# Recurrence of a memory layer: far slopes gathered by TensorE for six steps, border copies by ScalarE

### What is the reference?

```python
def step(M, kv):
    k_t, v_t = kv
    v_pred = jnp.einsum('bf,bfd->bd', k_t, M)
    surprise = jnp.linalg.norm(v_t - v_pred, axis=-1, keepdims=True)
    delta = k_t[:, :, None] * v_t[:, None, :]
    M = M + eta_c[None, :, None] * surprise[:, :, None] * delta
    return (_ln2(M), None)      # (M - mean) / sqrt(var + 1e-5) over (f, d)
M, _ = jax.lax.scan(step, M0, (kT, vT))   # M is 64 x 128 for each sequence
mem_out = jnp.einsum('btf,bfd->btd', q, M)
```

### Which lines change?

The slope rows of steps 8 to 15 ("far") are no longer turned by VectorE at steps 0 to 5. VectorE writes the six w of the four sequences as small diagonal matrices `w_diag` (4 x 4 for each step), in two instructions at steps 3 and 5; TensorE accumulates in bank 7 the far slopes as they were, the linear slopes of the border and the six products of a diagonal with the table's far cells, 80 columns each; ScalarE copies the sum back into the far slopes at step 6, and VectorE adds the turn of step 6 for the far rows at step 7. VectorE's own turns at steps 0 to 6 stop at row 8.

At the border the product bank is split: the linear and square parts stay in bank 2, and the linear parts and variance slopes are also formed in a second place, bank 7, from which ScalarE and no longer VectorE copies them. The outer product `spread` is cut at row 8 instead of 4, its far part is narrowed to columns 9 to 15, and it comes after level 0's first update and the clamp. ScalarE brings the memory's scaling forward from steps 6 to 9 to steps 5, 7, 8 and 9, and the copy of its factor from step 6 to step 4.

```diff
@@ -46,7 +46,8 @@
     Z_W, K_W = Z_AT[-1], CH * NR
     TAB_W = Z_W + K_W + 3 * CH
     LIN_W = 3 * CH
-    EARLY = 4
+    NEAR, BY_PE, HANDED = 8, 6, (4, 6)
+    MEM_STEPS = (5, 7, 8, 9)
     RHO_STEP = 3
     START_TAU = 2.0 ** -40
     TILES2 = F2 // P
@@ -174,6 +175,7 @@
             pick = sb("pick", [P, 2 * B - 1], scope=A)
             lin_part = sb("lin_part", [P, CH], scope=A)
             lin = sb("lin", [P, CH], scope=A)
+            w_diag = sb("w_diag", [B, BY_PE, B], scope=A)
             spread = sb("spread", [P, CH, CH], scope=A)
             of_sequence = sb("of_sequence", [P, B], scope=A)
             level = sb("level", [B, NR], scope=A)
...
@@ -330,6 +332,20 @@
 
         def rows_landed(c):
             return (c // 2 + 1) * 3 * B * 16
+
+        def parts_of(c):
+            return 4 * c - 2
+
+        def far_cells(c, u):
+            j0, nt, nu = Z_TILES[u // GROUP]
+            first = Z_AT[u // GROUP] + (u - j0) * nt * nu
+            z = now[0:B, c % 2, first:first + nt * nu].rearrange("p (t u) -> p t u", t=nt)
+            return z[:, NEAR - j0:nt, NEAR - j0:nu]
+
+        p_and_var = banks[7][0:B, 8 * CH:10 * CH].rearrange("p (a j) -> p a j", a=2)
+
+        def far_slopes(c):
+            return slope[:, c % 2, NEAR:CH, 2 * NEAR + 3:NR:2]
 
         def of(b):
 
@@ -765,6 +781,21 @@
                 pe.matmul(banks[4][0:F, :], ident[0:F, 0:F], flat(mem[:, :, :]), start=True, stop=False)
                 pe.matmul(banks[4][0:F, :], w_rows[:, :], vv_rows[:, half, :], start=False, stop=True).then_inc(mem_added, 1)
 
+            def far_rows(c):
+
+                pe.wait_ge(slope_parts, parts_of(c) + 3)
+                cells = (CH - NEAR) * (NU - NEAR - 1)
+                far = banks[7][0:B, 0:cells]
+                pe.matmul(far, ident[0:B, 0:B], far_slopes(c), start=True, stop=False)
+                if c >= 1:
+                    pe.matmul(far.rearrange("p (t u) -> p t u", t=CH - NEAR)[:, :, 0:CH - NEAR - 1], of_sequence[:, :],
+                              spread[:, NEAR:CH, NEAR + 1:CH], start=False, stop=False)
+                for u in range(BY_PE):
+                    if u == HANDED[0]:
+                        pe.wait_ge(slope_parts, parts_of(c) + 4)
+                    m = pe.matmul(far, w_diag[:, u, :], far_cells(c, u), start=False, stop=(u == BY_PE - 1))
+                m.then_inc(slope_out, 1)
+
             pe.wait_ge(mem_set, 1)
             pe.wait_ge(consts_ready, 2 + B)
             pe.wait_ge(gram_kept, 3 * B)
@@ -774,10 +805,9 @@
 
                 if c >= 1:
 
-                    for part, (bank, steps) in enumerate(((banks[7], slice(0, EARLY)), (banks[5], slice(EARLY, CH)))):
-                        pe.wait_ge(spread_made, 2 * (c - 1) + part + 1)
-                        pe.matmul(bank[0:B, 0:(steps.stop - steps.start) * CH], of_sequence[:, :],
-                                  spread[:, steps, :].rearrange("p t u -> p (t u)"), start=True, stop=True).then_inc(lin_done, 1)
+                    pe.wait_ge(slope_parts, parts_of(c) + 1)
+                    pe.matmul(banks[5][0:B, 0:NEAR * CH], of_sequence[:, :], spread[:, 0:NEAR, :].rearrange("p t u -> p (t u)"),
+                              start=True, stop=True).then_inc(slope_out, 1)
                 if c < NCH - 1:
 
                     pe.wait_ge(rep_in[half], rows_landed(c))
@@ -787,12 +817,12 @@
                     add_outer(1 - half)
                     pe.wait_ge(rho_made, c + 1)
                     pe.matmul(banks[3][0:F, 2 * B:3 * B], ones[0:B, :], rho_diag[:, :], start=True, stop=True).then_inc(rho_out, 1)
+                far_rows(c)
                 if c == NCH - 1:
                     for b in range(B):
                         m = pe.matmul(banks[6][of(b), 0:D], vT_all[:, c, b, :], woutT[:, :], start=True, stop=True)
                     m.then_inc(vw_done, 1)
                     pe.wait_ge(mem_scaled, c)
-                    pe.wait_ge(lin_kept, 2 * c)
                     for b in range(B):
                         m = pe.transpose(banks[5][:, b * F:(b + 1) * F], mem[:, b, :], ident[0:F, 0:F])
                     m.then_inc(vw_done, 1)
@@ -807,7 +837,7 @@
                     m.then_inc(cross_done, 1)
 
                     if c >= 1:
-                        pe.wait_ge(lin_kept, 2 * c)
+                        pe.wait_ge(slope_kept, 2 * c)
                     for b in range(B):
                         pe.matmul(banks[5][of(b), 0:b32], vT_all[:, c, b, :], vT_all[:, c, b, :], start=True,
                                   stop=True)
@@ -831,8 +861,9 @@
                     pe.wait_ge(squared, c + 1)
                     pe.wait_ge(prods_made, c + 1)
                     for b in range(B):
-                        m = pe.matmul(banks[2][0:B, 0:3 * CH], pick[:, B - 1 - b:2 * B - 1 - b],
-                                      prods[:, b, :, :].rearrange("p a j -> p (a j)"), start=(b == 0), stop=False)
+                        pe.matmul(banks[2][0:B, 0:2 * CH], pick[:, B - 1 - b:2 * B - 1 - b],
+                                  prods[:, b, 0:2, :].rearrange("p a j -> p (a j)"), start=(b == 0), stop=False)
+                        m = pe.matmul(p_and_var, pick[:, B - 1 - b:2 * B - 1 - b], prods[:, b, 0:3:2, :], start=(b == 0), stop=False)
                     m.then_inc(base_done, 1)
 
                 pe.wait_ge(rho_made, c + 1)
@@ -851,8 +882,9 @@
                         m = pe.matmul(banks[1][of(b), 0:CH + 1], xw[of(b), :], vv_next[of(b), :], start=False, stop=True)
                     m.then_inc(kv_prods_done, 1)
                     pe.wait_ge(turned, c + 1)
-                    pe.matmul(banks[2][0:B, 0:3 * CH], of_sequence[:, :], turns[:, :, :].rearrange("p a j -> p (a j)"), start=False,
+                    pe.matmul(banks[2][0:B, 0:2 * CH], of_sequence[:, :], turns[:, 0:2, :].rearrange("p a j -> p (a j)"), start=False,
                               stop=True).then_inc(products_done, 1)
+                    pe.matmul(p_and_var, of_sequence[:, :], turns[:, 0:3:2, :], start=False, stop=True).then_inc(products_done, 1)
             pe.wait_ge(w_rows_made, NCH)
             pe.wait_ge(vw_kept, 1)
             pe.matmul(banks[4][0:F, :], w_rows[:, :], vw[:, :], start=False, stop=True).then_inc(mw_done, 1)
@@ -1411,11 +1443,23 @@
                         ALU.add).then_inc(T_made, 1)
 
                 def turn_slopes(u):
-                    s = slope[:, half, u + 1:CH, 2 * u + 3:NR:2]
+                    end = NEAR if u <= BY_PE else CH
+                    s = slope[:, half, u + 1:end, 2 * u + 3:NR:2]
                     j0, nt, nu = Z_TILES[u // GROUP]
                     first = Z_AT[u // GROUP] + (u - j0) * nt * nu
-                    z = now[0:B, half, first:first + nt * nu].rearrange("p (t u) -> p t u", t=nt)[:, u + 1 - j0:nt, u - j0:nu]
+                    z = now[0:B, half, first:first + nt * nu].rearrange("p (t u) -> p t u", t=nt)[:, u + 1 - j0:end - j0, u - j0:nu]
                     counted(stt(s, z, w[:, 0, u:u + 1], s, ALU.mult, ALU.add))
+
+                def hand_over(lo, hi):
+                    shape = [B, hi - lo, B]
+                    tt(w_diag[:, lo:hi, :], w[:, 0, lo:hi].unsqueeze(2).to_broadcast(shape),
+                       ident[0:B, 0:B].unsqueeze(1).to_broadcast(shape), ALU.mult).then_inc(slope_parts, 1)
+
+                def take_far_back():
+                    dve.wait_ge(slope_kept, 2 * c + 1)
+                    s = far_slopes(c)
+                    counted(stt(s, far_cells(c, BY_PE), w[:, 0, BY_PE:BY_PE + 1], s, ALU.mult, ALU.add))
+                    dve.wait_ge(scan_chain, done)
 
                 dve.wait_ge(tab_in[half], landed(c))
                 if c >= 1:
@@ -1425,46 +1469,46 @@
                     dve.wait_ge(scan_chain, done)
                     counted(stt(lin[:, :], lin_tab[:, half, CH:2 * CH], banks[1][:, CH:CH + 1], lin_part[:, :], ALU.mult, ALU.add))
 
-                def spread_out(lo, hi):
-                    shape = [P, hi - lo, CH]
-                    return tt(spread[:, lo:hi, :], lin[:, lo:hi].unsqueeze(2).to_broadcast(shape),
-                              lin_tab[:, half, 2 * CH:3 * CH].unsqueeze(1).to_broadcast(shape), ALU.mult)
+                def spread_out(lo, hi, first):
+                    shape = [P, hi - lo, CH - first]
+                    tt(spread[:, lo:hi, first:CH], lin[:, lo:hi].unsqueeze(2).to_broadcast(shape),
+                       lin_tab[:, half, 2 * CH + first:3 * CH].unsqueeze(1).to_broadcast(shape), ALU.mult).then_inc(slope_parts, 1)
 
                 p_0, minus_q = level[:, 0:1], level[:, 1:2 * CH:2]
                 if c >= 1:
-                    dve.wait_ge(scan_chain, done)
-                    spread_out(0, EARLY).then_inc(spread_made, 1)
-                    spread_out(EARLY, CH).then_inc(spread_made, 1)
+                    lin_at = done
                     p_0, minus_q = banks[2][0:B, 0:1], banks[2][0:B, CH:2 * CH]
-                    dve.wait_ge(products_done, c)
```

(53 more changed lines are left out.)

### Where does the old version spend its time?

One profiled execution on the slowest core, in us unless ns is written; L12 is line 12 of the kernel. 1 busy time (PEld: TensorE's weight loads), 2 busy tenths in 40 slices (PEclk: granted clock), 3 DMA queues, 4 the chain that ended last, 5 costly groups with the idle time before them and its releaser, 6 DMA issues.

```text
span 1511.3 us, 27962 instructions
## 1 busy us (share of the span) xinstructions
PE 1058.0 (70%) x8088; PEld 679.3 (45%) x8088; DVE 1050.3 (69%) x5190; ACT 824.3 (55%) x2598; POOL 357.9 (24%) x363
## 2 busy tenths in 40 slices
PE   7998998998989995044455455545554554389997
PEld 3665665665657774022222222222222222158995
DVE  3555555556544553899999999999999999954444
ACT  3655565655633442166666666666666666643652
POOL 3765675776740010000000000000000000004214
PEclk9999999999999996555555555555555555579999
DMA  4000000000000113150000000000000000001211
GB/s 176 1 2 1 1 2 1 1 2 1 2 7 1 38 39 76 40 186 9 7 9 8 8 7 9 8 8 8 8 8 7 9 8 9 3 1 55 86 54 52
DMA packets 54984, 36.19 MB, mean 24 GB/s; under 512 B 31392, under 2 KB 50728, under 8 KB 54064
## 3 DMA queue, kind: packets, MB, share of 16 engines
q1 hardware_dynamic: 52336, 30.94, 7.1%
q0 software_dynamic: 1536, 3.15, 0.7%
q10 hardware_dynamic: 960, 0.31, 0.2%
HBM read 18.91 MB, written 13.97 MB: 22 GB/s over the span
## 4 chain that ended last, share of the span: by engine, by line
DVE 44%; PE 11%; issue 4%; DMA 1%; ACT 1%; DVEq 0%; SPq 0%; ACTq 0%; POOLq 0%; POOL 0%
DVE level L1213 13%; DVE partial L1213 8%; DVE slope L1213 8%; DVE step_w L1213 5%; DVE y L1213 5%; PE bank L1001 2%; PE bank L961 2%; PE bank L1016 2%; PE bank L972 2%; DVE spread L1210 1%; PE bank L848 1%; DVE prods L1213 1%; DVE xw L1489 1%; DVE lin L1213 1%; DVE x_rows L1213 0%
## 5 line engine op out<-in xcount | busy, mean ns | idle before, releaser
L487 POOL TENSOR_SCALAR probs<-probs,row_stats 128x512 f32<-128x512 f32 (+3 forms) x256 | 273.8, 1085 | 146.4 <-DVE row_stats L1226 146.3
L1824 ACT ACTIVATE w<-level,y 4x2 f32<-4x2 f32 x512 | 151.2, 295 | 197.7 <-DVE y L1213 181.2
L1712 ACT ACTIVATE probs<-masked,row_stats 128x512 f32<-128x512 f32 (+3 forms) x256 | 141.5, 554 | 168.2 <-DVE row_stats L1119 167.4
L1837 ACT ACTIVATE tau<-w,partial,slope 4x1 f32<-4x1 f32 x480 | 185.1, 386 | 51.8 <-DVE partial L1213 10.0
L821 PE MATMUL bank<-kg_all,mem 64*128 64x32 f32 x248 | 59.3, 400 | 174.2 <-ACT mem L1813 174.2
L525 POOL TENSOR_TENSOR rho<-level,neg_half 4x1 f32<-4x1 f32 x1 | 0.5, 538 | 716.6 <-DVE level L1484 716.6
L1213 DVE SCALAR_TENSOR_TENSOR slope<-now,w,slope 4x270 f32<-4x270 f32 (+14 forms) x480 | 149.9, 312 | 0.5 <-issue 0.5
L1213 DVE SCALAR_TENSOR_TENSOR level<-slope,w,partial 4x36 f32<-4x36 f32 (+15 forms) x512 | 117.1, 229 | 28.5 <-ACT slope L1829 5.8
L821 PEld LDWEIGHTS bank<-kg_all,mem 64*128 64x128 f32 x248 | 55.1, 324 | 177.4 <-ACT mem L1813 177.4
L1213 DVE SCALAR_TENSOR_TENSOR partial<-now,step_w,level 4x36 f32<-4x36 f32 (+15 forms) x512 | 116.8, 228 | 17.0
L1119 DVE CUSTOM_DVE_ANT_0 masked<-bank,mask 128x512 f32<-128x512 f32 (+3 forms) x256 | 114.9, 486 | 8.2 <-PE bank L600 7.2
(11 more groups left out here) (312 smaller groups left out, 2186.5 us busy)
## 6 DMA issues: line engine op xcount, KB each, us to landing
scratch_gram<-gram SPq DMA_DIRECT2D x3, 768.0 KB, 4.0
weights<-in_W SPq DMA_DIRECT2D x2, 1024.0 KB, 12.6
gg_rows<-scratch_g SPq DMA_DIRECT2D x128, 4.0 KB, 1.6
gg_rows<-scratch_gm SPq DMA_DIRECT2D x128, 4.0 KB, 1.7
vv_rows<-scratch_vt SPq DMA_DIRECT2D x128, 8.0 KB, 1.7
weights<-in_we SPq DMA_DIRECT2D x1, 2048.0 KB, 8.7
spare<-in_we SPq DMA_DIRECT2D x1, 2048.0 KB, 13.2
scratch_y<-vT_all SPq DMA_DIRECT2D x8, 256.0 KB, 2.6
```

The lines of the kernel that those rows point to most:

```text
L487: pool.tensor_scalar(probs[:, i % SLOTS, hh, 0:W], probs[:, i % SLOTS, hh, 0:W], row_stats[:, i % 8, hh, 2:3], None, ALU.mult).then_inc(pr ...
L1712: act.activation(probs[:, i % SLOTS, hh, 0:W], masked[:, i % 2, hh, 0:W], ACT.Exp, bias=row_stats[:, i % 8, hh, 0:1], scale=-1.0, accum_ou ...
L1824: act.activation(w[:, :, t:t + 1], level[:, 2 * t + 1:2 * t + 2].unsqueeze(1).to_broadcast([B, 2, 1]), ACT.Sqrt, bias=y[:, t:t + 1], scale ...
L1837: act.activation(tau[:, t + 1:t + 2], w[:, 0, t:t + 1], ACT.Sqrt, bias=partial[:, new:new + 1], scale=slope[:, half, t, new:new + 1]).then ...
```

### How fast was the old version?

| what | value |
|---|---|
| time, median of 3 runs | 1514.84 us (1513.79 to 1517.7) |
| profiled execution: its own time / its span | 1513.1 us / 1511.3 us |
| VectorE (DVE) busy | 1050.3 us, 69% |
| ScalarE (ACT) busy | 824.3 us, 55% |
| TensorE (PE) matmul busy | 1058.0 us, 70% |
| chain that ended last, by engine | DVE 44%, PE 11%, issue 4%, DMA 1%, ACT 1% |

### Faster or slower?

New time over old: 0.9827, so faster.

The changed kernel takes 1489.26 us (median of 4, 1486.25 to 1490.0) beside 1514.32 us of the kernel before: ratio 0.9827, 95% interval 0.9806 to 0.9849, 25 us less.

The account below looks back on a forecast made before the run. VectorE, busy 19.80 us of one chunk, was taken to nearly bound the recurrence. Per border 0.58 + 0.87 - 0.26 - 0.32 - 0.10 = 0.77 us, times 31 gives 24 us less: 1491 us, range 1480 to 1504.

Parts of the forecast that it names:

- three causes named for it: At the border: y starts about 0.27 us earlier, two copies leave VectorE, the wait is for fewer columns; together 0.58 us.
- The slope turns: Steps 0 to 6: 840 elements per row and chunk leave VectorE at 1.04 ns each, 0.87 us less, counting in full.
- The diagonals: VectorE's two hand-overs of w to TensorE in each chunk: about 0.13 us each given back, 0.26 in the sum.
- The far turn at step 7: VectorE at step 7: the far turn of 80 elements with its drain comes back, 0.32 us.
- TensorE's gather: Eight products of 80 columns, 2.5 us, ending about when ScalarE reaches step 6; 0.1 us of waiting allowed per chunk.
- The strongest rival of the prediction: ScalarE's far copy before w: a late gather loses 1.1 us per chunk instead of 0.10, 1522 us; chance of slower 0.06.
- The border: Between chunks: level 0's first update, at 913.83 us in the old profile, comes 0.58 us earlier.
- The outer product in front of y: At the border: level 0's first update goes ahead of the outer product, so y starts about 0.27 us earlier.
- The two copies moved to ScalarE: At the border: copies of parts and variance slopes leave VectorE for an idle ScalarE, part of the 0.58 us.
- The wait for linear slopes: Before level 0's first update: it waits for ScalarE's slopes, now 128 columns instead of 64 and then 192; within 0.58 us.

### Why was the prediction right, and which of its terms were not?

**Main cause.** The recurrence is bounded by what VectorE does in program order between two w, and the change takes 0.89 us per chunk of 16 steps out of it (21.55 to 20.66 us, sums of the medians of the steps; by the mean of whole chunks it is 0.84, 21.67 to 20.82). From the first y to the last the recurrence fell by 26.0 us (690.8 to 664.8) of the 26.9 by which the whole execution fell (1511.3 to 1484.4). The median time fell from 1514.32 to 1489.26 us, and 1491 had been predicted. Two things carry it: shorter slope turns at steps 0 to 6, and an outer product that no longer stands in front of the first y of a chunk. That the sum for the border came out nearly as forecast is in part luck: two of the three causes named for it brought nothing.

**The slope turns: right, with one small cost overlooked.** The prediction took 0.87 us per chunk off VectorE for 840 elements that are no longer turned, and gave back 0.26 for the two instructions that write w as diagonals. The seven turns fell from 2.75 to 1.87 us (482 to 332 ns at step 0, 450 to 308 at step 1, and so on to 213 at step 6), and steps 0 to 6, without the 0.11 us that the first linear update came earlier, became 0.67 us shorter for the 0.61 forecast. The diagonals cost less than forecast, 0.09 us at step 3 and 0.07 at step 5. But step 5 also lost 0.06 us that the prediction did not have: ScalarE's copy of the memory's factor moved from step 6 to step 4, its wait came to stand in front of w of step 5, and w started 0.30 us behind y instead of 0.24. No run put that copy back, so this cost is read from the trace alone. With all 16 rows turned by VectorE again, nothing gathered by TensorE, and the changed border kept, the kernel took 1505.81 us (ratio 0.9950 for 0.9827) and the steps 0.66 us more per chunk. Nothing was hidden: each turn stood between the level's linear update and the next y, and each of the steps 0, 1, 2, 4 and 6 fell by what its turn fell, within 0.01 us (at step 0 without that 0.11). Step 6 now takes 1.07 us, close to the 1.05 of step 13, which has hardly any turn left.

**The far turn at step 7: right.** 0.32 us was forecast for adding the turn of step 6 to the far rows at step 7; step 7 went from 1.14 to 1.47 us. In the kernel without the gather, where VectorE adds 56 linear slopes of each sequence there and turns nothing, it took 1.39.

**TensorE's gather: the waiting was over-estimated.** TensorE gathers the far slopes and ScalarE copies them back; of the 0.10 us of waiting allowed per chunk nothing shows in the medians. ScalarE's far copy stands directly behind tau. The strongest rival of the prediction, that a late gather holds up w because ScalarE takes the copy first, is real but was not near. With four more products of 80 columns in front of it, whose results are overwritten, the gather ended 1.07 us later, step 7 grew by 0.68 us and the kernel took 1506.45 us. So the room is about 0.4 us.

**The border: right in sum, two of its three reasons wrong.** The prediction had the first linear update 0.58 us earlier: the first y earlier by 0.27, two copies off VectorE, and a wait for fewer columns of linear slopes. It came 0.55 us earlier, measured from the multiplication of the cross terms (2.06 + 1.27 to 1.63 + 1.15). But 0.43 of it lies before y, where 0.27 had been put, and 0.11 behind y, where the rest, 0.31, had been put:

- The outer product in front of y was 0.36 of the 0.43, and probably all of it. With both of its parts put in front again (128 and 56 columns for 64 and 192 in the kernel before) y came at 1.99 us, with the near part alone at 1.86, with none at 1.63; before it was 2.06. So 0.13 came from moving the far part back and 0.23 from moving the near part back. The other 0.07 remains with both in front again; the narrower far part is its likely source, which was not tested by itself. Those kernels took 1499.48, 1495.14 and 1489.26 us.
- The two copies moved to ScalarE brought nothing. With them back on VectorE the kernel took 1487.49 us, ratio 0.9834 beside 0.9827, and the first partial came at 0.83 us behind y beside 0.82. One copy had filled a gap in which VectorE waited for its own result; the other had held the update before the partial by 0.09 us, and the change lost 0.08 of them again. It put two waits directly ahead of the partial, for ScalarE's copies and for VectorE's own update, and the trace has a semaphore instruction there, between update and partial, at all 31 borders. With the first of these waits moved ahead of the update, that instruction ran beside other work, the partial came at 0.75 us and step 0 took 1.65 us instead of 1.72. The Trainium skill, "VectorE: DVE Perf Modes", section "Rules for kernel authors", advises to "Minimize op *count*, not sems" for chained operations of VectorE; at this border two operations fewer changed nothing and one wait better placed gave 0.07 us, so here the measurement goes the other way. The Trainium skill, "Perfetto Trace Analysis", section "Identifying Dependency Chains", says that an instruction that waits for several engines may get semaphore instructions of its own in front of it. The trace agrees: it records that instruction with 0.02 us, and 0.04 us pass on either side of it.
- The wait for linear slopes held the first linear update in neither kernel. The prediction read from the idle time of 0.19 us in front of it, put down to ScalarE's slope copy, that the update of the kernel before waits for the slopes. That row is misleading. In the program the update waits only for the first of the two copies, and that one ended at 0.65 us behind y, before the partial had started (0.83). What stood in front of the update was VectorE's own stream: the partial ended at 1.08 us, then one semaphore instruction ended at 1.12 and a second one ran from 1.17 to 1.22, and the update started at 1.27. In the changed kernel a single one, ending at 1.11, stands between the partial and the update. So the update starts 0.33 us behind the start of the partial instead of 0.43, and it does so in all seven kernels with the new border. When ScalarE's copy of the slopes ended 0.23 us sooner (0.81 for 1.04 us behind y) the update stayed at 1.16.

The 0.11 us behind y are thus 0.09 won by the copies, 0.08 lost again to the semaphore instruction ahead of the partial, and 0.10 won by one such instruction fewer behind it.

**Sum.** 0.55 + 0.67 - 0.33 = 0.89 us per chunk for 0.77 forecast. The difference is the 0.10 us of waiting that did not come, 0.06 more at steps 0 to 6, and 0.03 less at the border.

### What carries over to other kernels?

Cost a serial loop by the in-order stream of the engine that closes it, step by step: what left the stream counted in full here down to steps of 1.07 us, except where it had filled a gap in which the engine waited for its own result. Put work that feeds a later step behind the first instruction that others wait for; that was worth 0.36 us per border here, the copies that were moved to an idle engine nothing. A helper engine that hands its result over through another engine's in-order stream is free only until it is late: 1.07 us of lateness cost 0.68 us per chunk here, so measure the room by making the helper longer. Count the semaphore instructions in front of the instructions of the loop too, and ask of a wait in the profile whether the program waits for that at this place: the wait put down to ScalarE's slope copy was not one.

### What did the runs show of the hardware that was not expected?

- A second semaphore wait directly ahead of a VectorE instruction cost 0.07 us: 0.31 us from the start of one 4x2 update to that of the partial that needs it, 0.25 with one of the two waits moved ahead of the update, and the same work in between. Behind the partial, one semaphore instruction more cost 0.10 us (0.43 for 0.33 us from the partial to the linear update). On ScalarE a second wait ahead of w at step 5 moved w from 0.24 to 0.30 us behind y.
- A VectorE instruction that does not depend on the one ahead starts before it ends: a copy of 0.15 us at 1027.50 was followed at 1027.58, and the 0.28 us outer product of 128 columns at 1023.24 by y at 1023.44. One that does depend on it started 0.25 us after the start of a 0.21 us update, with or without a 0.22 us copy between the two.
